# One gram matmul per sample on its column set, and a PSUM bank for each group of transposes

## The chip, the cores and the metric

The kernel runs on one core of one Trainium2 chip. Its time is the device time of one execution in microseconds (us). Names of engines are those of the profile: PE is TensorE's matmuls, PEld its weight loads, DVE is VectorE, ACT is ScalarE, POOL is GpSimd, SP is SyncE. "Tile" means a block of 128 samples throughout.

## What is computed

A recommendation model over 2048 samples: 26 embedding rows of 64 values a sample, gathered from tables, and one dense embedding from a two-layer network; all dot products between pairs of these 27 vectors; then four dense layers.

```python
B, NF, D, V, NDENSE = (2048, 26, 64, 12500, 13)
h = jax.nn.relu(dense @ dw1 + db1)
dense_emb = jax.nn.relu(h @ dw2 + db2)
sparse_emb = emb_tables[f_ids, sparse_idx]
emb = jnp.concatenate([dense_emb[:, None, :], sparse_emb], axis=1)
inter = jnp.einsum('bfd,bgd->bfg', emb, emb)
iu0, iu1 = jnp.triu_indices(emb.shape[1], k=1)
pairs = inter[:, iu0, iu1]
z = jnp.concatenate([emb.reshape(emb.shape[0], -1), pairs], axis=1)
z = jax.nn.relu(z @ ow1 + ob1)
z = jax.nn.relu(z @ ow2 + ob2)
z = jax.nn.relu(z @ ow3 + ob3)
return z @ ow4 + ob4
```

`inter` is the gram of a sample: 27 x 27 dot products, of which 351 are used. All is in 32-bit floats.

## The kernel before

The samples are worked through in 16 tiles of 128, each on the 128 partitions. The program is written by hand, a list of instructions for each engine with semaphores between them; what stands in an engine's list is done in that order. A tile passes through these steps:

- **Gather.** POOL issues one indirect gather for each of the 26 features of a tile (L292), 128 rows of 64 values, into `emb`, a ring of four tiles. For ten of the tiles (`OWN`) the last feature is fetched row by row by SP and ACT instead (`fetch`, L241), so POOL issues 406 gathers in all. Before the first gather of tile t it waits until tile t-2 has been transposed, its hidden layer turned (`h1_turned`) and its gram made (`gram_done`, L288).
- **Transposes.** PE transposes two features at a time (128 x 128) in four groups of 4, 4, 4 and 1 (`GROUPS`, `transposes`, L686) into `tr_ps`, which has two banks of PSUM: groups 0 and 2 share one and groups 1 and 3 the other, so groups 2 and 3 wait until the slots of groups 0 and 1 have been copied. ACT takes groups 0 and 2 out of PSUM, DVE groups 1 and 3: once as features (`evac_features`) and once regrouped (`group_slots`) into `slots`, ordered by sample.
- **First layer.** PE multiplies the features by `ow1` (`features1`, L743) into `l1_ps`.
- **Gram.** A sample's number within its tile is set times 32, plus half times 16, plus j: four sets of 32, two halves of 64 partitions, j from 0 to 15. Before, one matmul serves one j and one half for all four sets at once (`gram`, L725): the 128 weight columns are four sets of 32 slots, the 108 moving columns four sets of 27, so of the 128 x 108 results only the four blocks on the diagonal are wanted. It is made in two parts, `gram(t, 0)` at the end of tile t's round and `gram(t, 1)` behind the first transposes of tile t+1. DVE and ACT copy each set's block into `gram_c` (`gram_copies`, L362 and L507, two copies for each engine and half), and DVE transposes that in 32 x 32 blocks (`turn_gram`, L374), so that each sample's gram lies on the sample's partition.
- **Pairs.** ACT extends and picks the 351 pairs (`pick_pairs`, L519), PE turns them (`turn_pairs`, L717), DVE copies them (`pairs_copy`, L350), and PE adds their part to the first layer (`pairs1`, L762). Then come the relu, the turn of the hidden layer (`turn_hidden1`, L771; the matmul of L774) and its copy.
- **Upper layers.** The three upper layers run on batches of up to four tiles (`BATCHES`); their stages (b, s) are spread over the rounds, one at the end of a round (`end_stage`) and in tiles 13 and 14 some in the middle (`mid_stages`). They borrow PSUM banks (`upper_ps`).

A round of PE for tile t before: `transposes(t, 0)`, `gram(t-1, 1)`, `features1(t, 0, 5)`, `turn_pairs(t-1)`, `pairs1(t-1)`, `transposes(t, 1)`, `turn_hidden1(t-1)`, `features1(t, 5, 9)`, `transposes(t, 2)` and `(t, 3)`, `features1(t, 9, 14)`, `gram(t, 0)`, and an upper stage.

The last tile (15) is written out by hand, with five groups of transposes (`LAST_GROUPS`). Its gram (`last_gram`, L802) was already different: the two upper sets are made by 64 x 64 matmuls into borrowed banks (L816) and copied into place by DVE and ACT (`move_twos`, L404 and L584); the two lower sets are made by one matmul a sample, 64 partitions by 32 weight columns and 27 moving columns, written to the set's own 32 partitions (L825). DVE then transposes all four out of PSUM (`turn_last_gram`, L411). Behind it PE runs the rest of the first layer with the weights as the stationary side (`last_features1`, the matmul of L854), then `turn_last_pairs` (L835), `last_pairs1` (L861) and the other layers.

A float32 matmul of the program appears in the trace as two passes, each with a weight load; a transpose as one.

## Time and profile before

| what | value |
|---|---|
| median of 3 runs | 532.12 us (531.58 to 532.66) |
| the profiled execution | 532.47 us |
| its span, first to last instruction | 530.4 us |
| mean granted TensorE clock | 0.928 |
| busy PE / PEld | 446.7 us / 237.3 us, 2262 instructions each |
| busy DVE / ACT | 155.2 us / 150.1 us |
| busy POOL | 385.6 us |

Busy times are shares of the whole span and cover stages with different limits. PE's matmuls are pipelined and their ends are modelled, so a high busy time doesn't say that PE is the limit. "Issue" in the profile is time in which an engine waited for nothing that the profile shows. The time beside the span, 532.47 - 530.4 = 2.07 us, lies around the program's instructions.

### The profile page before, as it was taken

Reading aid. Unit: us, or ns where it says so; the run is one execution under the profiler, and the core shown is the slowest. Engines: PE = TensorE matmul, PEld = TensorE weight load, DVE = VectorE, ACT = ScalarE, POOL = GpSimd, SP = SyncE. Lnnn points to the kernel's source line nnn. Section 1 sums busy time; section 2 is a strip of 40 time slices with the busy share of each in tenths; the row PEclk is TensorE's granted clock in tenths of the full one; section 3 lists DMA queues with packets and bytes.
Section 4 is the critical chain, followed back from the end, with each engine's and each line's share of the span. In section 5 each row is a group of like instructions: output and inputs, shape, how many; then the busy total and the mean of one; then the engine's idle time right before and its main releaser. Section 6 shows DMA issues by size and latency. Waiting matters only on the chain.

```text
span 530.4 us, 8428 instructions
## 1 busy us (share of the span) xinstructions
PE 446.7 (84%) x2262; PEld 237.3 (45%) x2262; DVE 155.2 (29%) x297; ACT 150.1 (28%) x337; POOL 385.6 (73%) x410
## 2 busy tenths in 40 slices
PE   5958968687786979988696997988979899998998
PEld 1325424353442534444352443535334354535687
DVE  2311503323141321423332132331422323251342
ACT  2403213231241312423231241323223231422442
POOL 5777777777777777777777777777777777777740
PEclk9998989889797997999899797999897899999999
DMA  8321131111111111111111111111111111111110
GB/s 266 112 46 27 29 80 27 28 27 28 29 27 29 27 29 30 26 30 27 29 30 26 28 28 29 29 27 31 26 28 29 25 29 25 28 27 25 29 22 3
DMA packets 19429, 19.56 MB, mean 37 GB/s; under 512 B 9760, under 2 KB 10787, under 8 KB 19369
## 3 DMA queue, kind: packets, MB, share of 16 engines
q0 software_dynamic: 12992, 13.33, 11.5%
q1 hardware_dynamic: 5202, 5.26, 3.2%
q10 hardware_dynamic: 1188, 0.44, 0.4%
q8 instruction: 18, 0.29, 0.2%
q14 instruction: 29, 0.24, 0.1%
HBM read 18.99 MB, written 0.01 MB: 36 GB/s over the span
## 4 chain that ended last, share of the span: by engine, by line
POOL 53%; PE 23%; issue 19%; DMA 3%; DVE 1%; ACT 1%; POOLq 0%
POOL emb L292 52%; PE l_ps L759 7%; PE gram_ps L738 3%; PE l_ps L767 3%; DMA emb<-table_dram,rows 2%; PE tr_ps L791 1%; PE l_ps L854 1%; PE gram_ps L854 1%; POOL own L292 1%; PE tr_ps L700 1%; PE gram_ps L791 1%; PE l_ps L750 1%; PE l_ps L774 1%; ACT h L533 1%; DVE pairs L352 1%
## 5 line engine op out<-in xcount | busy, mean ns | idle before, releaser
L292 POOL DMA_INDIRECT emb<-table_dram,rows x396 | 375.9, 949 | 123.8 <-issue 119.4
L759 PE MATMUL l_ps<-w_sb,feat 128*128 128x512 f32 x390 | 202.4, 668 | 3.7 <-ACT feat L496 2.7
L759 PEld LDWEIGHTS l_ps<-w_sb,feat 128*128 128x128 f32 x390 | 80.1, 216 | 107.5 <-issue 100.0
L371 DVE COPY gram_c<-gram_ps 32x432 f32<-32x432 f32 x60 | 36.6, 610 | 150.8 <-PE gram_ps L738 150.4
L700 PE MATMUL tr_ps<-ident_sb,emb 128*128 128x128 f32 x194 | 35.7, 308 | 51.3 <-DMA emb<-table_dram,rows 50.3
L738 PEld LDWEIGHTS gram_ps<-slots 64*128 64x128 f32 x960 | 58.5, 195 | 15.8 <-issue 13.4
L738 PE MATMUL gram_ps<-slots 64*128 64x108 f32 x960 | 63.9, 285 | 1.3 <-DVE gram_c L371 1.3
L700 PEld LDWEIGHTS tr_ps<-ident_sb,emb 128*128 128x128 f32 x194 | 25.0, 154 | 82.3 <-issue 68.1
L516 ACT COPY gram_c<-gram_ps 32x432 f32<-32x432 f32 x60 | 30.5, 509 | 104.9 <-PE gram_ps L738 104.3
L338 DVE COPY feat<-tr_ps 128x512 f32<-128x512 f32 (+1 forms) x32 | 15.7, 492 | 141.1 <-PE tr_ps L700 141.0
L496 ACT COPY feat<-tr_ps 128x512 f32<-128x512 f32 (+1 forms) x32 | 18.5, 577 | 128.8 <-PE tr_ps L700 128.0
L767 PE MATMUL l_ps<-w1p_sb,pairs 118*128 118x512 f32 x90 | 42.6, 609 | 9.8 <-DVE pairs L352 9.8
L504 ACT COPY slots<-tr_ps 64x256 f32<-64x256 f32 (+1 forms) x128 | 50.4, 394 | 1.1
L347 DVE COPY slots<-tr_ps 64x256 f32<-64x256 f32 (+1 forms) x124 | 43.0, 347 | 1.3
L533 ACT ACTIVATE h<-l_ps 128x512 f32<-128x512 f32 x15 | 9.0, 597 | 68.8 <-PE l_ps L767 68.8
L767 PEld LDWEIGHTS l_ps<-w1p_sb,pairs 118*128 118x128 f32 x90 | 15.9, 189 | 27.8 <-issue 15.3
L378 DVE STREAM_TRANSPOSE gram_b<-gram_c 128x864 f32<-128x864 f32 x15 | 28.1, 1871 | 0.8
L791 PE MATMUL tr_ps<-h1t,w_sb 128*128 128x512 f32 x48 | 22.1, 603 | 0.0
L352 DVE COPY pairs<-tr_ps 118x384 f32<-118x384 f32 x15 | 8.4, 558 | 34.7 <-PE tr_ps L721 34.7
L750 PE MATMUL l_ps<-w1d_sb,dense_e 64*128 64x512 f32 x30 | 18.4, 698 | 0.0
L522 ACT COPY gram_b<-gram_b 128x169 f32<-128x169 f32 x15 | 5.0, 334 | 28.4 <-DVE gram_b L378 28.4
L791 PEld LDWEIGHTS tr_ps<-h1t,w_sb 128*128 128x128 f32 x48 | 8.7, 189 | 9.6 <-issue 9.1
(114 smaller groups left out, 219.9 us busy)
## 6 DMA issues: line engine op xcount, KB each, us to landing
own<-table_dram SPq DMA_DIRECT2D x896, 0.2 KB
emb<-table_dram,rows POOLq DMA_INDIRECT x396, 2.5
own<-table_dram ACTq DMA_DIRECT2D x384, 0.2 KB
w_sb<-ow_dram SPq DMA_DIRECT2D x3, 1024.0 KB, 8.9
w1p_sb<-ow_pairs_dram SPq DMA_DIRECT2D x1, 708.0 KB
w_sb<-ow_dram SPq DMA_DIRECT2D x1, 512.0 KB
w_sb<-ow_dram SPq DMA_DIRECT2D x1, 256.0 KB, 11.8
idx_raw<-idx_dram ACTq DMA_DIRECT2D x1, 208.0 KB, 6.6
```

The lines of the kernel that those rows point to most:

```text
L292: pool.indirect_dma_start(out=pair_of(t, c // 2)[:, c % 2 * D:(c % 2 + 1) * D], out_offset=None, in_=table, in_offset=bass.IndirectOffsetO ...
L347: last = nc.vector.tensor_copy(slots[t % 2][h * D:(h + 1) * D, :, :, base:base + b - a], src[:, h])
L371: last = nc.vector.tensor_copy(dst, src)
L378: nc.vector.transpose(gram_b[t % 2][:, 0:SLOTS, :], gram_c[:].rearrange("p i g -> p g i")).then_inc(gram_turned, 1)
L504: last = nc.scalar.copy(slots[t % 2][h * D:(h + 1) * D, :, :, base:base + b - a], src[:, h])
L516: last = nc.scalar.copy(dst, src)
L700: last = nc.tensor.transpose(tr_ps[:, n % 2, (k - a) * P:(k - a + 1) * P], pair_of(t, k), ident_sb[:])
L738: mm = nc.tensor.matmul(gram_ps[:, bank, r * GCOLS:(r + 1) * GCOLS], x.rearrange("p c f -> p (c f)"), x[:, :, 0:SLOTS], start=True, stop=True)
L750: nc.tensor.matmul(l1_ps[t % 2][:], dense_e[:, t * P:(t + 1) * P], w1d_sb[:], start=True, stop=False)
L759: nc.tensor.matmul(l1_ps[t % 2][:], feat[t % 2][:, n - 1, :], w1_sb[:, n - 1, :], start=False, stop=False)
L767: mm = nc.tensor.matmul(l1_ps[t % 2][:], pairs[t % 2][:, c, :], w1p_sb[:, c, :], start=False, stop=c == PC - 1)
L791: mm = nc.tensor.matmul(upper_ps(b, s)[:, 0:n], w2_sb[:, k, s * P:(s + 1) * P], h1t[b % 2][:, k, 0:n], start=(k == 0), stop=(k == M1 - 1))
```

## The change

Every tile now has the gram that only the lower sets of the last tile had: one matmul for each sample, on the 32 partitions of its set, into two banks, one for each half; `gram(t)` is made in one piece at the end of the round, and `gram(t-1, 1)` is gone from the next one. DVE transposes it straight out of PSUM, and `gram_c` and all `gram_copies` are gone, as is the special gram of the last tile with `move_twos`. The two banks that this frees go to `tr_ps`, which has a bank for each group of transposes; the turned pairs share the bank of group 3. Waits follow: groups 2 and 3 no longer wait for the slots of groups 0 and 1, group 3 waits for the copy of the pairs, the gram waits for DVE's turn of the gram before. `turn_pairs(t-1)` moves up on PE to the place of the half gram, and on ACT `pick_pairs(t-1)` moves up ahead of `evac_features(t, 0)`. Upper stages of the last batches borrow other banks.

```diff
-        tr_ps = psum("tr_ps", [P, 2, CHUNK])
-        gram_ps = psum("gram_ps", [P, SETS, CHUNK])
+        tr_ps = psum("tr_ps", [P, NG, CHUNK])
+        gram_ps = psum("gram_ps", [P, 2, CHUNK])
...
+        def bank(t, n):
+            return (0, 1, 0, 1, 3)[n] if t == LAST else n
...
-                return gram_ps[:, 2 + s, :]
+                return gram_ps[:, s, :]
             if b == 4:
-                return l1_ps[0][:] if s == 1 else gram_ps[:, 3, :]
+                return (l1_ps[0][:], gram_ps[:, 0, :], gram_ps[:, 1, :], l1_ps[0][:])[s]
             return tr_ps[:, 1, :]
...
+        def turned(c):
+
+            return tr_ps[0:PR, NG - 1, (c + 1) * P:(c + 2) * P]
...
-                        pool.wait_ge(gram_done, 2 * t - 2)
+                        pool.wait_ge(gram_done, t - 1)
...
             def turn_gram(t):
-                dve.wait_ge(gram_copied, 4 * t + 4)
+                dve.wait_ge(gram_done, t + 1)
                 if t >= 2:
                     dve.wait_ge(pairs_picked, t - 1)
-                nc.vector.transpose(gram_b[t % 2][:, 0:SLOTS, :],
-                                    gram_c[:].rearrange("p i g -> p g i")).then_inc(gram_turned, 1)
+                src = gram_ps[:].rearrange("p h (j g) -> p g (h j)", g=QUAD)[:, 0:SLOTS, :]
+                nc.vector.transpose(gram_b[t % 2][:, 0:SLOTS, :], src).then_inc(gram_turned, 1)
...
             for t in range(LAST):
                 if t >= 1:
-                    gram_copies(t - 1, 0)
                     if end_stage(t - 1):
                         upper_act(*end_stage(t - 1))
+                    pick_pairs(t - 1)
                 evac_features(t, 0)
                 group_slots(t, 0)
                 if t >= 1:
-                    gram_copies(t - 1, 1)
-                    pick_pairs(t - 1)
                     hidden1(t - 1)
...
             def transposes(t, n):
                 a, b = GROUPS[n]
-                if n >= 2:
-                    pe.wait_ge((slots_act, slots_dve)[n % 2], 2 * t + 1)
...
-                if n == 2 and t >= 1:
+                if n == 3 and t >= 1:
                     pe.wait_ge(pairs_in, t)
...
-            def gram(t, half):
-                if half == 0:
+            def gram(t):
+                if t == LAST:
+                    pe.wait_ge(slots_act, 2 * LAST + 4)
+                    pe.wait_ge(slots_dve, 2 * LAST + 3)
+                else:
                     pe.wait_ge(dense_slot, t + 1)
                     pe.wait_ge(slots_act, 2 * t + 2)
                     pe.wait_ge(slots_dve, 2 * t + 2)
-                    if t == 14:
-                        pe.wait_ge(upper_out, out_count((3, 1)))
-                if 2 * t + half > 0:
-                    pe.wait_ge(gram_copied, 4 * t + 2 * half)
-                for j in range(half * HALF // 2, (half + 1) * HALF // 2):
-                    for h in range(2):
-                        x = slots[t % 2][h * D:(h + 1) * D, j]
-                        bank, r = 2 * h + j // SETS % 2, j % SETS
-                        mm = nc.tensor.matmul(gram_ps[:, bank, r * GCOLS:(r + 1) * GCOLS],
-                                              x.rearrange("p c f -> p (c f)"), x[:, :, 0:SLOTS],
-                                              start=True, stop=True)
+                if t >= 1:
+                    pe.wait_ge(gram_turned, t)
+                if t >= 14:
+                    pe.wait_ge(upper_out, out_count((3, 1) if t == 14 else (4, 2)))
+                for j in range(HALF):
+                    for c in range(SETS):
+                        for h in range(2):
+                            x = slots[t % 2][h * D:(h + 1) * D, j, c]
+                            mm = nc.tensor.matmul(gram_ps[c * QUAD:(c + 1) * QUAD, h, j * QUAD:j * QUAD + SLOTS],
+                                                  x, x[:, 0:SLOTS], start=True, stop=True)
                 mm.then_inc(gram_done, 1)
...
                 transposes(t, 0)
                 if t >= 1:
-                    gram(t - 1, 1)
+                    turn_pairs(t - 1)
                 features1(t, 0, 5)
                 if t >= 1:
-                    turn_pairs(t - 1, 2 * t + 1)
                     pairs1(t - 1)
...
                 last_features1(11, 12, (0, 1))
-            last_gram()
+            pe.wait_ge(dense_slot, LAST + 1)
+            gram(LAST)
             last_features1(11, 12, (2, 3))
```

Three places show the new order. First PE, from the end of tile 10's round into tile 11's (`feat` are features for the first layer, `slots` the regrouped ones for the gram, `pairs` the picked pairs, `w1d` the dense part). Before:

```order
L759 MATMUL l_ps<-w_sb,feat 128x512 x5
L738 MATMUL gram_ps<-slots 128x108 x16
L796 MATMUL tr_ps<-h,w_sb 128x512 x2
L700 MATMUL tr_ps<-ident_sb,emb 128x128 x4
L738 MATMUL gram_ps<-slots 128x108 x16
L750 MATMUL l_ps<-w1d_sb,dense_e 128x512
L759 MATMUL l_ps<-w_sb,feat 128x512 x4
L721 MATMUL tr_ps<-ident_sb,pairs_b 118x128 x3
L767 MATMUL l_ps<-w1p_sb,pairs 128x512 x3
```

And the same place of the changed kernel, whose line numbers differ (L690 is `features1`, L670 the gram, L729 the upper layer, L631 the transposes, L651 the turn of the pairs, L698 `pairs1`):

```order
L690 MATMUL l_ps<-w_sb,feat 128x512 x5
L670 MATMUL gram_ps<-slots 32x27 x128
L729 MATMUL tr_ps<-h,w_sb 128x512 x2
L631 MATMUL tr_ps<-ident_sb,emb 128x128 x4
L651 MATMUL tr_ps<-ident_sb,pairs_b 118x128 x3
L681 MATMUL l_ps<-w1d_sb,dense_e 128x512
L690 MATMUL l_ps<-w_sb,feat 128x512 x4
L698 MATMUL l_ps<-w1p_sb,pairs 128x512 x3
```

The half gram behind the transposes is gone, the whole gram stands ahead of the upper layer, and the turn of the pairs has moved up from behind the features to the place of the half gram.

Second ACT at the same place, from the upper layer's `hidden3` (ACTIVATE into `h`) to the relu of tile 10's hidden layer. Before:

```order
L516 COPY gram_c<-gram_ps 32x2x216 x2
L544 ACTIVATE h<-tr_ps,bias_sb 128x512
L496 COPY feat<-tr_ps 128x512
L504 COPY slots<-tr_ps 64x64x4 x4
L516 COPY gram_c<-gram_ps 32x2x216 x2
L522 COPY gram_b<-gram_b 128x13x13
L528 COPY pairs_b<-gram_b 128x351
L533 ACTIVATE h_0<-l_ps 128x512
```

Now (L469 and L475 are the pick):

```order
L491 ACTIVATE h<-tr_ps,bias_sb 128x512
L469 COPY gram_b<-gram_b 128x13x13
L475 COPY pairs_b<-gram_b 128x351
L455 COPY feat<-tr_ps 128x512
L463 COPY slots<-tr_ps 64x64x4 x4
L480 ACTIVATE h_0<-l_ps 128x512
```

The gram copies are gone, and the pick of tile 10's pairs stands ahead of the copies of tile 11's first group.

Third PE at the end, from the last transpose (`own`) to the turn of the pairs. Before, of the 32 rows that alternate between the two 64 x 64 shapes' banks the first and the last:

```order
L713 MATMUL tr_ps<-ident_sb,own 128x128
L800 MATMUL gram_ps<-h,w_sb 1x128
L854 MATMUL l_ps<-feat,w_sb 128x128 x2
L816 MATMUL tr_ps<-slots 64x54
L816 MATMUL l_ps<-slots 64x54
...
L816 MATMUL gram_ps<-slots 64x54
L816 MATMUL tr_ps<-slots 64x54
L825 MATMUL gram_ps<-slots 32x27 x64
L854 MATMUL gram_ps<-feat,w_sb 128x128 x2
```

And now:

```order
L644 MATMUL tr_ps<-ident_sb,own 128x128
L733 MATMUL l_ps<-h,w_sb 1x128
L759 MATMUL l_ps<-feat,w_sb 128x128 x2
L670 MATMUL gram_ps<-slots 32x27 x128
L759 MATMUL tr_ps<-feat,w_sb 128x128 x2
```

32 matmuls of 64 x 54 and 64 of 32 x 27 have become 128 of 32 x 27; what stands around them is the same but for the banks.

## Rows read from the trace of the kernel before

**Rows 1.** The page's costliest groups: count, busy us, mean ns, idle us before with releaser.

```profile
L292 POOL DMA_INDIRECT emb<-table_dram,rows x396 | 375.9, 949 | 123.8 <-issue 119.4
```

**Rows 2.** Waits of POOL: us in total, times, longest us.

```profile
POOL emb L292 <- issue: 119.4, 391, 0.3
POOL emb L292 <- PE l_ps L774: 1.2, 4, 0.3
```

**Rows 3.** Timeline of POOL: start us, us; first gather, tile 12's first, the last.

```profile
3.69 1.08 POOL L292 DMA_INDIRECT emb<-table_dram,rows  x1 [3.23 <-DVE rows L315]
...
386.65 0.95 POOL L292 DMA_INDIRECT emb<-table_dram,rows  x1 [0.30 <-issue]
...
511.72 0.95 POOL L292 DMA_INDIRECT own<-table_dram,rows  x1 [0.30 <-issue]
```

**Rows 4.** Timeline of PE and ACT, from tile 10's round into tile 11's.

```profile
361.95 2.04 PE L738 MATMUL gram_ps<-slots 64*128 64x108 f32 x32
363.92 1.98 PE L796 MATMUL tr_ps<-h,w_sb 128*128 128x512 f32 x4
367.55 0.66 PE L700 MATMUL tr_ps<-ident_sb,emb 128*128 128x128 f32 x4 [1.65 <-DMA emb<-table_dram,rows]
368.14 2.77 PE L738 MATMUL gram_ps<-slots 64*128 64x108 f32 x32
382.50 0.66 PE L774 MATMUL l_ps<-ident_sb,h 128*128 128x128 f32 x4 [0.25 <-ACT h L533]
...
365.94 0.69 ACT L544 ACTIVATE h<-tr_ps,bias_sb 128x512 f32<-128x512 f32 x1 [0.88 <-PE tr_ps L796]
374.11 0.33 ACT L522 COPY gram_b<-gram_b 128x169 f32<-128x169 f32 x1 [2.13 <-DVE gram_b L378]
374.47 0.79 ACT L528 COPY pairs_b<-gram_b 128x351 f32<-128x351 f32 x1
```

**Rows 5.** Groups by line and shape, columns as in Rows 1.

```profile
L371 DVE COPY gram_c<-gram_ps 32x432 f32<-32x432 f32 x60 | 36.6, 610 | 150.8 <-PE gram_ps L738 150.4
L516 ACT COPY gram_c<-gram_ps 32x432 f32<-32x432 f32 x60 | 30.5, 509 | 104.9 <-PE gram_ps L738 104.3
L378 DVE STREAM_TRANSPOSE gram_b<-gram_c 128x864 f32<-128x864 f32 x15 | 28.1, 1871 | 0.8
```

**Rows 6.** Timeline of PE in the last tile (L816: first and last of 64).

```profile
514.38 0.30 PE L713 MATMUL tr_ps<-ident_sb,own 128*128 128x128 f32 x1
515.55 0.26 PE L816 MATMUL tr_ps<-slots 64*64 64x54 f32 x1
...
517.41 0.22 PE L816 MATMUL tr_ps<-slots 64*64 64x54 f32 x1
517.56 1.28 PE L825 MATMUL gram_ps<-slots 64*32 64x27 f32 x128
518.77 0.71 PE L854 MATMUL gram_ps<-feat,w_sb 128*128 128x128 f32 x4
...
521.10 0.38 PE L835 MATMUL tr_ps<-ident_sb,pairs_b 128*118 128x128 f32 x2
```

**Rows 7.** Timeline of DVE and ACT behind the last gram.

```profile
518.89 1.08 DVE L411 STREAM_TRANSPOSE gram_b<-gram_ps 128x864 f32<-128x864 f32 x1 [0.48 <-PE gram_ps L825]
520.29 0.45 DVE L423 COPY pairs_b<-gram_b 128x169 f32<-128x169 f32 x1
...
520.00 0.51 ACT L593 COPY pairs_b<-gram_b 128x182 f32<-128x182 f32 x1 [1.76 <-DVE gram_b L411]
```

**Rows 8.** Page and windows (last three columns: granted clock, DMA share, GB/s).

```profile
PE 446.7 (84%) x2262; PEld 237.3 (45%) x2262; DVE 155.2 (29%) x297; ACT 150.1 (28%) x337; POOL 385.6 (73%) x410
...
q8 instruction: 18, 0.29, 0.2%
...
518.10:518.30 0.20, 0.20 (x46) 0.20 (x36) 0.20 (x2) 0.14 (x1) 0.00 (x0) 1.00 0.30 82
...
522.25:522.45 0.20, 0.20 (x4) 0.20 (x4) 0.00 (x0) 0.00 (x0) 0.00 (x0) 1.00 0.30 82
```

More of the change, by code:

```diff
@@ L343, in group_slots @@
                 for half, base in ((0, a), (1, NP + a)):
-                    src = tr_ps[half * D:(half + 1) * D, n % 2, 0:(b - a) * P].rearrange(
+                    src = tr_ps[half * D:(half + 1) * D, bank(t, n), 0:(b - a) * P].rearrange(
                         "p (k c h j) -> p h j c k", k=b - a, h=2, j=HALF)
@@ L396, in evac_half @@
                 a, b = LAST_GROUPS[n]
-                src = tr_ps[0:D, n % 2, 0:(b - a) * P].rearrange("p (k c) -> p k c", c=P)
+                src = tr_ps[0:D, bank(LAST, n), 0:(b - a) * P].rearrange("p (k c) -> p k c", c=P)
                 nc.vector.tensor_copy(feat[LAST % 2][0:D, a:b, :], src).then_inc(feat_dve, 1)
-            def move_twos():
-                for part in range(2):
-                    dve.wait_ge(last_two, 2 * part + 2)
-                    for h in range(2):
-                        last = nc.vector.tensor_copy(*two_move(h, part, 3))
-                last.then_inc(last_moved, 1)
-            def turn_last_gram():
-                dve.wait_ge(gram_done, 2 * LAST + 1)
-                dve.wait_ge(last_moved, 2)
-                src = gram_ps[:, 0:2, :].rearrange("p k (j g) -> p g (k j)", g=QUAD)[:, 0:SLOTS, :]
-                nc.vector.transpose(gram_b[LAST % 2][:, 0:SLOTS, :], src).then_inc(gram_turned, 1)
             def pick_high_pairs():
@@ L464, in _ @@
             evac_features(15, 4)
[L465 to L466 removed]
+            turn_gram(LAST)
             pick_high_pairs()
@@ L576, in evac_half @@
                 a, b = LAST_GROUPS[n]
-                src = tr_ps[D:P, n % 2, 0:(b - a) * P].rearrange("p (k c) -> p k c", c=P)
+                src = tr_ps[D:P, bank(LAST, n), 0:(b - a) * P].rearrange("p (k c) -> p k c", c=P)
                 nc.scalar.copy(feat[LAST % 2][D:P, a:b, :], src).then_inc(feat_act, 1)
-            def move_twos():
-                for part in range(2):
-                    act.wait_ge(last_two, 2 * part + 2)
-                    for h in range(2):
-                        last = nc.scalar.copy(*two_move(h, part, 2))
-                last.then_inc(last_moved, 1)
             def pick_low_pairs():
@@ L662, in _ @@
             result(4)
-            move_twos()
             pick_low_pairs()
@@ L699, in transposes @@
                 for k in range(a, b):
-                    last = nc.tensor.transpose(tr_ps[:, n % 2, (k - a) * P:(k - a + 1) * P], pair_of(t, k),
+                    last = nc.tensor.transpose(tr_ps[:, bank(t, n), (k - a) * P:(k - a + 1) * P], pair_of(t, k),
                                                ident_sb[:])
@@ L903, in _ @@
                 features1(t, 9, 14)
-                gram(t, 0)
+                gram(t)
                 if end_stage(t):
                     upper(*end_stage(t), 2 * t + 2)
-            gram(14, 1)
+            transposes(15, 0)
+            turn_pairs(14)
             upper(3, 3, 30)
-            transposes(15, 0)
             last_features1(0, 5)
-            turn_pairs(14, 31)
             pairs1(14)
@@ L918, in _ @@
             upper(4, 1, 31)
-            pe.wait_ge(pairs_in, 15)
+            pe.wait_ge(slots_act, 2 * LAST + 1)
             last_transposes(2)
```

120 lines of the change are left out of this document (23 added, 97 removed).

## The prediction, as put on record before the changed kernel ran

> **What bounds the kernel now.** I read the costliest groups first, then the waits of POOL, then POOL's timeline. The groups put one line far ahead in length: 396 indirect gathers of L292 at 949 ns each, with 119.4 us of "issue" idle between them [rows 1]. The waits say that this idle is no waiting: 391 gaps of at most 0.3 us for issue, and four gaps of the same 0.3 us that are written down to TensorE [rows 2]. So the gathers go out as a train, one each 1.25 us. The train starts at 3.69 us, and its last gather (number 406, the `own` one of tile 15) ends at 511.72 + 0.95 = 512.67 [rows 3]. Nothing on TensorE, VectorE or ScalarE holds it up, so 96.7% of the 530.4 us span is a count of gathers times their pitch, and the change touches neither.
>
> What is left is the tail from 512.67 to 530.4, 17.7 us: the last gather lands, TensorE transposes it at 514.38 [rows 6], and then the last tile runs through gram, pairs and four layers with little to hide behind. Time can be won or lost in two ways only: in this tail, or by making POOL wait.
>
> **Could POOL come to wait?** It waits for three counts before a tile's first gather; the latest of them is `h1_turned` of the tile two before (its gram and its transposes are done earlier in the round). Tile 12 begins at 386.65 [rows 3], and the turn it needs (L774) ends at 382.50 + 0.66 = 383.16 [rows 4]: 3.5 us to spare, the least that I found of the 14 tiles that wait. In that round the change takes a half gram of 2.77 us out from between the transposes of tile 11 and its features, and adds the other half to the gram before, ahead of the upper layer. It also moves `turn_pairs` forward, right behind `transposes(t, 0)`, where TensorE must now wait for a chain of other engines. The gram of tile 10 starts at 361.95 [rows 4]. At 2.38 us (below) it ends at 364.33. DVE's transpose costs 1.08 us if it is as quick from PSUM as the last tile's, 1.87 if it is as slow as the others [rows 5, 7]: I take 1.08, since the operands are those of L411, and it ends by 365.5. ScalarE now has `hidden3` ahead of the pick: the upper layer starts 0.4 us later than the 363.92 of before, so `hidden3` ends near 365.94 + 0.4 + 0.69 = 367.0, and the two pick copies (0.33 and 0.79) end near 368.2 [rows 4]. TensorE is done with the first transposes at 367.55 + 0.66 = 368.2, the start of which is set by a landing gather. So the new wait is about zero, at most 0.8 us with the slow transpose, and `evac_features(11, 0)`, now behind the pick on ScalarE, can start as soon as the transposes are done, as it does before. The row fetches that ScalarE issues keep their places behind the slot copies, and SP's queue is not touched. The half gram that is gone outweighs both: `turn_hidden1` comes some 2 us earlier and POOL's spare grows to over 5 us. I cost the whole middle at nothing.
>
> **The change part by part.** *Tiles 0 to 14.* A tile's gram was 64 TensorE matmul instructions (32 matmuls, each in two passes) in two halves of 2.04 us, up to 2.77 at the lower clock [rows 4]. It becomes 128 matmuls, 256 instructions of 64x32 weights and 27 columns. These exist already: 128 of them (L825) make the end of the last tile's gram, on two of the four column sets, in 1.28 us [rows 6]. The first start to the last end is 127 steps and one duration of 0.19, so a step is (1.28 - 0.19) / 127 = 8.6 ns. What a step costs with all four sets in turn no row shows. Bounds: if the positions of the array (a half of the rows by a set) are what limits, eight of them give half a step, 4.3 ns; at the far end stands the step of the 64x64 pieces L816, 64 starts from 515.55 to 517.41 [rows 6], 29.5 ns. I take 8.6: same shape, and only the number of sets differs. The Trainium skill ("TensorE: Matmul & The Clock Gate", "Wait — 56ns, not 53.3ns?") says that starts never come closer than about 25 ns; the 8.6 ns of L825 disagree, and a gram by that rule would be 255 x 0.025 + 0.19 = 6.6 us, the tail 3.3 us longer.
>
> A gram is then 255 x 0.0086 + 0.19 = 2.38 us against 2 x 2.04: 1.7 us less in each of 15 tiles, 25 us of TensorE. Four gram copies a tile go from DVE (36.6 us in all) and four from ScalarE (30.5), and DVE's transpose may save 0.8 us a tile [rows 5]. All of it lies beside the train of gathers and gives nothing. A bank for each transpose group drops the wait of groups 2 and 3 for the slot copies; what is late next is the gather that they transpose. Group 3 now waits for `pairs_in` as group 2 did, and the gram for the turn of the gram before: both are done half a round earlier. Nothing again.
>
> *The last tile.* Up to the gram nothing moves: the landing sets 514.38, and the one transpose, the result matmul and half a feature group lead to 515.55. Before: 64 instructions of L816, then 128 of L825, ending at 517.56 + 1.28 = 518.84, so 3.29 us [rows 6]. Now: 256 of L825's kind, 2.38 us, ending at 517.93. Saved: 0.91. Both engines' copies of the two upper sets (`move_twos`) go too; they ended before the gram did, so their removal is worth nothing.
>
> Behind the gram two strands run beside each other. DVE transposes (518.89, 1.08) and picks until 520.74, ScalarE picks until 520.51 [rows 7]. TensorE does the rest of the features from 518.77 and reaches `turn_last_pairs` at 521.10 without idling [rows 6]. TensorE is last, by 0.36 us. Both strands move with the gram's end, so the order stays and the 0.91 us arrives whole at the result.
>
> The sum: the profiled execution took 532.47, so 532.47 - 0.91 = 531.56. The median of the three runs, 532.12, is 0.35 below that execution, so **531.2 us** on the median. A measurement of this kernel tells from no change about 0.2%, 1.06 us; 0.91 is just inside.
>
> **The rivals.**
>
> *Positions overlap further (0.20).* The step falls to 4.3 ns, the gram is 255 x 0.0043 + 0.19 = 1.29 us, 2.00 saved: 530.1. For it: 128, 64 and 32 weight columns in two, two and four positions stepped 57 (2.04 us, 32 instructions, less 0.27 for one), 29.5 and 8.6 ns [rows 4, 6], which is 114, 59 and 34 ns for each position, nearly in proportion. Against: eight positions ask for an instruction each 2.2 ns, faster than any row. The Trainium skill ("TensorEngine Tiling (Array Packing)", "Tiling Modes") says that 64x32 tiles are eight independent ones; by that alone this rival would be the forecast. No run here shows eight.
>
> *The code comes late (0.17), which ends on the other side.* Place: the same gram, now 512 instructions with the weight loads. TensorE's 4524 instructions came as 18 packets of 16 KB, 251 each [rows 8]: the gram is two packets in 2.4 us. The nearest two in the tail stand at 518.1 and 522.3, 4.15 us apart [rows 8], and nothing shows TensorE waiting for one. A wait of 0.5 us leaves 0.4 saved, 531.7; at 0.91 the gain is gone; past 2 us the kernel is slower by 0.2%. If packets can come no closer than 4.15 us, the second half of the gram (1.1 us) ends 5.25 us after the start: 1.96 lost, 534.1. Most of this chance, 0.12, I give to the small wait, as a packet needs under 4 us only by what the rows happen to show.
>
> *The lower clock reaches the tail (0.05).* TensorE now idles more ahead of it. The granted clock is 1.00 in both stretches of the tail [rows 8], which is 2.4 GHz; in the round above, after an idle stretch until 367.55, the half gram took 2.77 for 2.04 [rows 4]. At half the clock gram and features of the tail, 2.38 + 2.33, would double: 535.9. Against: tile 15's gathers keep TensorE at work up to 514.
>
> *The sets do not overlap (0.03).* With four sets in turn the step falls back to the 29.5 ns of L816: 7.7 us for the gram, 4.4 lost, 536.5. Against it stand the 8.6 ns, which need two sets beside each other. The page's 25 ns would be this rival at 535.4.
>
> **How the numbers follow.** The forecast has 0.55, alone 530.8 to 531.6. Faster by over 0.2% is below 531.06: the overlap rival (0.19 of its 0.20) and the third of the forecast's own spread that lies there (0.17): 0.36. Slower by over 0.2% is above 533.2: 0.05 of late code, 0.04 of the clock, 0.03 of no overlap: 0.12. The rest, 0.52, is within 0.2%. The range runs from 530.0, below the overlap rival, to 532.6, past the small code wait; about 0.1 is left out.
>
> **What would show it.** Right: the last gather still ends at 512.6 to 512.7, all POOL gaps are 0.3 us, the last gram starts near 515.5, lasts 2.3 to 2.5 us, and `turn_last_pairs` follows 2.3 us after its end without idling. A gram of 1.3 us shows the first rival; gaps between its starts with a code packet in them the second; a clock under 1 behind 514 the third. Wrong altogether: a POOL gap over 0.3 us, or a tail whose change is not the gram's.

## The result, and the profile after

| | before | after |
|---|---|---|
| median of 5 runs each, same chip | 532.12 us (531.3 to 532.66) | 539.12 us (538.59 to 541.74) |
| the profiled execution, its span | 532.47, 530.4 us | 541.74, 539.6 us |
| mean granted clock | 0.928 | 0.902 |

The ratio is 1.0145 (95% interval 1.0121 to 1.017): 7 us slower, where I had forecast 0.9 us faster and a range that ended at 532.6. The profiled execution of the change is the slowest of its five.

POOL did what was forecast. These are its waits and the last row of its timeline in the kernel after (columns as in [rows 2, 3]):

```profile
POOL emb L281 <- issue: 119.3, 391, 0.3
POOL emb L281 <- PE l_ps L705: 1.2, 4, 0.3
```
```profile
510.61 0.94 POOL L281 DMA_INDIRECT own<-table_dram,rows  x1 [0.30 <-issue]
```

No gap is above 0.3 us, and the last gather ends at 511.55, 1.1 us earlier than in the profiled execution before. That is not the change's doing: two runs of the kernel before with a few matmuls added at the start (shift_6, shift_26 below) have the last gather start at 510.56 and 510.76. The whole loss, and this 1.1 more, stands behind it. On the page the chain that ended last has changed hands (the first line is the page of before), and the code queue q8 carries 41 packets for 18 [rows 8]:

```profile
POOL 53%; PE 23%; issue 19%; DMA 3%; DVE 1%; ACT 1%; POOLq 0%
```
```profile
q8 instruction: 41, 0.67, 0.5%
...
PE 55%; POOL 19%; issue 11%; ACT 6%; ACTq 5%; DMA 3%; DVE 1%; POOLq 0%
...
L670 PE MATMUL gram_ps<-slots 64*32 64x27 f32 x4096 | 62.4, 201 | 19.3 <-issue 13.8
```

The waits of PE (us in all, times, longest; the first line is from before) hold two new ones and a large third, and the wait for gathers has shrunk from 50.3 to 17.6 us:

```profile
PE tr_ps L700 <- DMA emb<-table_dram,rows: 50.3, 25, 6.2
```
```profile
PE tr_ps L651 <- ACT pairs_b L475: 18.4, 13, 2.0
PE tr_ps L631 <- DMA emb<-table_dram,rows: 17.6, 7, 4.9
PE l_ps L690 <- ACT feat L455: 15.2, 11, 2.0
PE gram_ps L670 <- issue: 13.8, 29, 2.5
```

L670, the gram, waits 29 times for "issue", which is for nothing that the profile shows; nine of these waits are over 0.5 us and make up 10.0 of the 13.8. The tail in PE's timeline, to be held against [rows 6]:

```profile
519.34 0.27 PE L644 MATMUL tr_ps<-ident_sb,own 128*128 128x128 f32 x1
...
520.49 1.56 PE L670 MATMUL gram_ps<-slots 64*32 64x27 f32 x163
...
524.58 1.17 PE L670 MATMUL gram_ps<-slots 64*32 64x27 f32 x93 [2.53 <-issue]
525.68 1.22 PE L759 MATMUL tr_ps<-feat,w_sb 128*128 128x128 f32 x4
...
530.11 0.63 PE L741 MATMUL tr_ps<-ident_sb,pairs_b 128*118 128x128 f32 x2
```

Three losses can be read off. TensorE comes to the own transpose at 519.34 for 514.38, **5.0 us** late. The gram lasts until 525.75, 5.26 us for 3.29, **2.0** more, and 2.53 of it is one pause in mid-gram. The features behind it take from 525.68 to 530.11, 4.43 us for the 2.33 of [rows 6], **2.1** more: their groups of four last 1.06 us where they lasted 0.61. The granted clock goes with it (windows: length, PE busy, PEclk, DMA share, GB/s): 0.50 is the lower level, 1.2 GHz, where [rows 8] had 1.00.

```profile
525.00:530.00 5.00, 5.00 (x87) 0.50 0.02 3
```

The first 163 matmuls took 1.56 us, (1.56 - 0.19) / 162 = 8.5 ns a step. The forecast's 8.6 was right; the pause it did not have.

### The profile page after: what moved, and what is told of

The parts are those of the page before. It is cut to its first block, busy times and chain, and to the rows that moved or that the text cites. A ratio compares the mean times of both kernels' runs of the same rounds, so it can differ in the third digit from the quotient of the medians.

```text
span 539.6 us, 14126 instructions
## 1 busy us (share of the span) xinstructions
PE 452.8 (84%) x5206; PEld 236.0 (44%) x5206; DVE 104.9 (19%) x233; ACT 116.9 (22%) x273; POOL 384.7 (71%) x410
## 3 DMA queue, kind: packets, MB, share of 16 engines
q1 hardware_dynamic: 5202, 5.26, 3.2%
## 4 chain that ended last, share of the span: by engine, by line
PE 55%; POOL 19%; issue 11%; ACT 6%; ACTq 5%; DMA 3%; DVE 1%; POOLq 0%
PE l_ps L690 21%; POOL emb L281 18%; PE gram_ps L670 9%; PE l_ps L698 6%; PE tr_ps L724 6%; ACTq L235 5%; PE l_ps L681 3%; DMA emb<-table_dram,rows 2%; PE tr_ps L729 2%; ACT pairs_b L475 1%; PE l_ps L759 1%; PE tr_ps L759 1%; ACT h L480 1%; PE tr_ps L651 1%; ACT feat L455 1%
## 5 line engine op out<-in xcount | busy, mean ns | idle before, releaser
L690 PE MATMUL l_ps<-w_sb,feat 128*128 128x512 f32 x390 | 198.6, 659 | 16.1 <-ACT feat L455 15.2
L690 PEld LDWEIGHTS l_ps<-w_sb,feat 128*128 128x128 f32 x390 | 78.4, 211 | 119.6 <-issue 97.4
L670 PE MATMUL gram_ps<-slots 64*32 64x27 f32 x4096 | 62.4, 201 | 19.3 <-issue 13.8
L670 PEld LDWEIGHTS gram_ps<-slots 64*32 64x32 f32 x4096 | 50.7, 109 | 40.5 <-issue 39.8
L463 ACT COPY slots<-tr_ps 64x256 f32<-64x256 f32 (+1 forms) x128 | 50.3, 393 | 1.1
L631 PE MATMUL tr_ps<-ident_sb,emb 128*128 128x128 f32 x194 | 34.2, 301 | 18.7 <-DMA emb<-table_dram,rows 17.6
L356 DVE STREAM_TRANSPOSE gram_b<-gram_ps 128x864 f32<-128x864 f32 x16 | 17.3, 1083 | 155.8 <-PE gram_ps L670 155.8
L631 PEld LDWEIGHTS tr_ps<-ident_sb,emb 128*128 128x128 f32 x194 | 25.9, 154 | 46.2 <-issue 28.8
L698 PE MATMUL l_ps<-w1p_sb,pairs 118*128 118x512 f32 x90 | 41.1, 592 | 0.0
L724 PE MATMUL tr_ps<-h1t,w_sb 128*128 128x512 f32 x48 | 30.7, 798 | 0.0
L698 PEld LDWEIGHTS l_ps<-w1p_sb,pairs 118*128 118x128 f32 x90 | 17.0, 190 | 21.1 <-issue 21.1
L651 PE MATMUL tr_ps<-ident_sb,pairs_b 128*118 128x128 f32 x45 | 9.5, 327 | 18.4 <-ACT pairs_b L475 18.4
L681 PE MATMUL l_ps<-w1d_sb,dense_e 64*128 64x512 f32 x30 | 21.9, 816 | 0.0
L724 PEld LDWEIGHTS tr_ps<-h1t,w_sb 128*128 128x128 f32 x48 | 11.9, 259 | 14.8 <-issue 14.6
L469 ACT COPY gram_b<-gram_b 128x169 f32<-128x169 f32 x15 | 4.9, 327 | 61.8 <-DVE gram_b L356 61.8
L651 PEld LDWEIGHTS tr_ps<-ident_sb,pairs_b 128*118 128x118 f32 x45 | 5.4, 155 | 22.3 <-ACT pairs_b L475 22.3
```

Of the source, the lines that this page charges most:

```text
L463: last = nc.scalar.copy(slots[t % 2][h * D:(h + 1) * D, :, :, base:base + b - a], src[:, h])
L631: last = nc.tensor.transpose(tr_ps[:, bank(t, n), (k - a) * P:(k - a + 1) * P], pair_of(t, k), ident_sb[:])
L651: mm = nc.tensor.transpose(turned(c), pairs_b[t % 2][:, c * PR:(c + 1) * PR], ident_sb[:])
L670: mm = nc.tensor.matmul(gram_ps[c * QUAD:(c + 1) * QUAD, h, j * QUAD:j * QUAD + SLOTS], x, x[:, 0:SLOTS], start=True, stop=True)
L681: nc.tensor.matmul(l1_ps[t % 2][:], dense_e[:, t * P:(t + 1) * P], w1d_sb[:], start=True, stop=False)
L690: nc.tensor.matmul(l1_ps[t % 2][:], feat[t % 2][:, n - 1, :], w1_sb[:, n - 1, :], start=False, stop=False)
```

## The experiments

Two theories stood. **A**: the new order (pairs turned and picked earlier) makes TensorE late in the rounds. **B**: the 512 instructions of a gram run faster than their code arrives; the pauses, and the lower clock behind them, are the loss. The kernel before was run beside every group of runs, with medians of 531.8 to 532.2.

**turn_late: the order undone, the gram kept.**

```
  transposes(t, 0)
- turn_pairs(t - 1)
  features1(t, 0, 5)
+ turn_pairs(t - 1)
  pairs1(t - 1)
```
On ScalarE `pick_pairs(t - 1)` goes back behind `group_slots(t, 0)`, and tile 15 likewise.

> The change in full, but TensorE turns the pairs of tile t-1 behind the five feature matmuls of tile t again, and ScalarE picks them behind the evacuation and grouping of tile t's first group, as before the change. In the changed kernel TensorE reaches tile 15's own transposes at 519.34 us where it reached them at 514.38 before, and it waits 18.4 us in all for the picked pairs and 15.2 us for features in the rounds. Theory A (the new order makes TensorE late): those waits go, tile 15's own transposes start by about 515.5, the time falls by 3 to 5 us, to 534 to 536. Theory B (the 512 instructions of a gram run dry of code, and TensorE is late through the grams themselves and the lower clock behind them): the grams stay at 3.8 to 5.4 us, own transposes stay past 518, the time moves by less than 1.5 us, 537.6 to 540.

Measured: 537.95 (535.01 to 541.45 in 4 runs), ratio 1.0108 (1.005 to 1.0167). The waits for picked pairs are gone, but others stand in their place, and the grams still wait:

```profile
PE tr_ps L631 <- DMA emb<-table_dram,rows: 33.4, 15, 5.7
PE gram_ps L670 <- issue: 13.4, 23, 2.5
PE l_ps L698 <- DVE pairs L341: 9.8, 15, 0.7
```

The own transpose came at 517.69, 1.65 us earlier than in the change, where A had 515.5 and B a time past 518. By this run the order may be worth a little over 1 us, within the spread; it is not the loss.

**gram_again: four more grams behind the end, alone on the chip.**

```
  last_layer4()
+ pe.wait_ge(last_y, 1)
+ for again in range(4):
+     gram(LAST)
```

> The change, and behind the last result four more grams of tile 15 one after the other (2048 instructions for TensorE, 4 times 256 passes), with no wait between them and nothing else running; their results are not used. It measures a gram by itself. By the step of 8.4 to 8.6 ns they take 4 times 2.2, 8.8 us at the full clock. Theory B (code supply): a pause in each, 4 to 5.5 us for each, 16 to 22 us for the four, and code packets of 16 KB beside every pause. If the pauses in the rounds came from the gathers instead (their instructions running on GpSimd beside a gram), these four have none, and take 8.8 to 10 us.

Measured: 566.43 in a single execution. PE's timeline shows the four grams by themselves:

```profile
536.21 2.05 PE L670 MATMUL gram_ps<-slots 64*32 64x27 f32 x220 [0.45 <-ACT y L565]
540.43 1.62 PE L670 MATMUL gram_ps<-slots 64*32 64x27 f32 x127 [2.18 <-issue]
544.48 1.50 PE L670 MATMUL gram_ps<-slots 64*32 64x27 f32 x128 [2.43 <-issue]
547.93 1.69 PE L670 MATMUL gram_ps<-slots 64*32 64x27 f32 x127 [1.95 <-issue]
...
559.62 1.51 PE L670 MATMUL gram_ps<-slots 64*32 64x27 f32 x128 [2.44 <-issue]
563.35 0.66 PE L670 MATMUL gram_ps<-slots 64*32 64x27 f32 x39 [2.22 <-issue]
```

This is the clearest picture of the case. TensorE runs 128 matmul instructions, which with their weight loads are 256, one 16 KB packet, and then stands for about 2.2 us, seven times, with no other engine at work. From 540.43 to 563.35 six blocks start, 3.82 us each. All four take 27.8 us, above both theories' numbers: I had expected a pause for each gram and not for each half. The code packets came as expected, one for each pause: between 536 and 564 us q8 carries seven of 16 KB, and each starts 2.3 to 2.6 us before the block behind the pause. Theory B stands, with a number: **in grams back to back, a block starts about 3.8 us after the block before it started**. The last gram of the change fits it. Its border stands behind 163 matmuls, the border before that 128 earlier, 0.30 us into the gram, at 520.79; 3.82 later is 524.61, and the row says 524.58. It isn't a law for every border: in the change, counted from the borders of tiles 12 and 14, two fall into tile 13's gram, at 460.71 and 462.65, only 1.9 us apart, and there is no pause. There a packet had started at 459.27, before the first of the two, while TensorE was still at its features.

The Trainium skill ("Advanced Engine Details and Errata", "ISA Cache") speaks of lines of 256 instructions and of only two of them, which agrees with blocks of 128 matmuls; that the same list gives TensorE 128 KB, which would be eight such lines, does not show in seven pauses of about 2 us. Where the Trainium skill calls the cost of crossing a 16 KiB boundary "mostly hidden" ("Runtime: NRT & Kernel Launch", "Instruction fetch mechanics") the rows differ: each crossing in these grams costs 2 to 2.4 us.

**half_code: the same columns with half the instructions.**

```
- for j in range(HALF):
+ for j in range(0, HALF, 2):
...
-     x = slots[t % 2][h * D:(h + 1) * D, j, c]
-     mm = nc.tensor.matmul(gram_ps[c * QUAD:(c + 1) * QUAD, h, j * QUAD:j * QUAD + SLOTS],
-                           x, x[:, 0:SLOTS], start=True, stop=True)
+     x = slots[t % 2][h * D:(h + 1) * D, j:j + 2, c]
+     to = gram_ps[c * QUAD:(c + 1) * QUAD, h, j * QUAD:(j + 2) * QUAD].rearrange(
+         "p (j g) -> p j g", g=QUAD)[:, :, 0:SLOTS]
+     mm = nc.tensor.matmul(to, x[:, 0], x[:, :, 0:SLOTS], start=True, stop=True)
```

> The change, but every matmul of the grams streams two samples' columns (54 of them) past the first one's weights: the same columns and the same places written, with half the instructions (256 in place of 512 for a gram). The products of every second sample are then not its own. Four grams in a row have shown a block of 256 instructions to come about 3.8 us after the block before it started to run, so Theory B says: with 256 instructions for a gram at most a short pause is left, a gram is 2.3 to 3.2 us, the last one about 2.4, the lower clock behind it goes, TensorE keeps up in tiles 12 to 14 and the time falls by 6 to 8 us, to 531 to 533, which is what I had forecast for the change. Theory A (the order in the rounds) leaves TensorE late: no more than 2 us less than the change, above 537. If the cost is in writing to four positions, and not in the supply of instructions, the columns are as many and the time stays at 538 to 540.

Measured: **530.07**, ratio 0.9964 (0.9947 to 0.998), 9.05 us less than the change and faster than before, a little below B's range. The last gram takes 1.42 us without a pause, less than B's 2.4 as well, PE again waits for gathers in most rounds, and the chain belongs to POOL:

```profile
514.26 1.42 PE L672 MATMUL gram_ps<-slots 64*32 64x54 f32 x128
```
```profile
PE tr_ps L631 <- DMA emb<-table_dram,rows: 74.1, 30, 5.8
PE tr_ps L651 <- ACT pairs_b L475: 10.6, 8, 1.5
```
```profile
POOL 70%; issue 24%; PE 3%; DMA 2%; POOLq 0%; DVE 0%; ACT 0%
```

The columns are as many and go to the same places, so it is not the writing to four positions. The order of the change is still in this kernel, and its wait for the pick (10.6 us, eight times) costs nothing that the end sees. As the main cause, theory A falls.

**late_half: the old order beside it.**

> Half the instructions as in the run before it, and the pairs turned behind the feature matmuls again, in the order of the kernel before. Theory B: the order costs nothing once TensorE has time, within 0.5 us of that run, 531 to 533. Theory A: the order alone has a price beside the code, 1 to 2 us less than that run.

Measured: 529.88, ratio 0.9955 (0.9936 to 0.9974). By the medians the same as half_code: once the code is out of the way the order has no price.

**half_rounds and half_last: where the 9 us stand.** The edit of half_code, in tiles 0 to 14 alone, and in tile 15 alone.

> Half the instructions in the grams of tiles 0 to 14 (two samples' columns past the first one's weights, so every second sample's products are not its own), the full 512 in tile 15. It splits the 9 us between the rounds and the tail. Theory B: the rounds are in time, TensorE reaches tile 15's gram by 514 to 515.5, and only the tail pays: a pause of 2 to 2.7 us in the last gram and 1.6 to 2.1 us for features at the lower clock, so 3.5 to 5 us over the run with half the instructions everywhere: 533.5 to 535. If the loss were the tail's alone, the time stays near 539; if it were the rounds' alone, it falls to 530 to 531.

> The other part: the full 512 instructions in tiles 0 to 14, half of them in tile 15. Theory B: TensorE reaches tile 15's gram some 5 us late, at 519 to 521, as in the change, but that gram takes 1.4 us and the clock behind it stays: 4 to 5.5 us less than the change, 533.5 to 535.5. If the loss were the tail's alone, 530 to 531; if the rounds' alone, near 539.

Measured: 534.62 (ratio 1.0039, 1.0024 to 1.0054) and 535.22 (1.006, 1.0037 to 1.0083). Both as Theory B had it. Over half_code the full code costs 4.55 us in the tail and 5.15 in the rounds; the two make 9.7, the whole 9.05. Not all of it is waiting: a gram of 256 matmuls without a pause would be 255 x 0.0085 + 0.19 = 2.36 us, half_code's is 1.42, so 0.9 of the tail's 4.55 are the matmuls themselves. The timelines of PE, first of half_rounds, then of half_last:

```profile
514.02 1.56 PE L673 MATMUL gram_ps<-slots 64*32 64x27 f32 x163
517.84 0.98 PE L673 MATMUL gram_ps<-slots 64*32 64x27 f32 x93 [2.26 <-issue]
```
```profile
518.57 1.42 PE L673 MATMUL gram_ps<-slots 64*32 64x54 f32 x128
```

The one begins in time and pauses; the other begins 4.3 us behind half_code's 514.26 and runs through, and the clock behind it stays at 1.00 (518.0 to 523.5).

**before_last_new: the tail of the change on the kernel before.** Tile 15's gram as in the change (4 sets on their own partitions, no `move_twos`), the rest as before.

> The kernel before, with tile 15's gram alone done the new way: 256 passes of 32 columns on the sets' own partitions, no copies. The rounds are untouched, so own transposes start at 514.4. The sum of my prediction gives 2.38 us for the gram and 0.9 us less, 531.2. Theory B gives a pause of 1 to 2.7 us inside the gram and a lower clock behind it: gram 4 to 5.3 us, time 533.5 to 536. Theory A, where the loss is the order in the rounds alone: within 0.5 us of before, or faster by up to 0.9.

Measured: 534.48, ratio 1.0063 (1.0037 to 1.0088): 2.7 us slower, with the pause and the lower clock in place (0.71 in the window from 520 to 525):

```profile
514.59 1.97 PE L790 MATMUL gram_ps<-slots 64*32 64x27 f32 x211
518.53 0.58 PE L790 MATMUL gram_ps<-slots 64*32 64x27 f32 x45 [1.97 <-issue]
```

The border falls behind 211 matmuls here, so the pause is elsewhere in the gram, and the gram takes 4.52 us.

**last_old: the other way round, the change with the old last gram.**

> The change in tiles 0 to 14, but tile 15's gram computed as before the change: two sets together in a matmul to 64 partitions, two sets at their place, and four copies. Theory B (a gram of 512 instructions runs dry of code, and the clock then falls): the last gram goes from 5.26 back to 3.3 to 4 us and the features behind it from 4.43 towards 2.4, and the time falls by 2.5 to 4 us, to 535 to 536.6. Theory A (lateness through the order in the rounds is the whole loss, and in the tail the gram's pause is covered): the tail starts at 519.3 as in the changed kernel, and the time stays within 1 us of 539.1.

Measured: 539.34 (537.36 to 541.37), ratio 1.0124 (1.0086 to 1.0162): nothing gained, against Theory B's number. The old gram, 384 instructions, does not run through here either. A border now falls into its second part:

```profile
525.04 1.03 PE L731 MATMUL gram_ps<-slots 64*32 64x27 f32 x98
527.11 0.45 PE L731 MATMUL gram_ps<-slots 64*32 64x27 f32 x30 [1.04 <-issue]
```

and the gram, from 523.03 on, takes 4.5 us in place of 3.29. In the trace B's share of the tail is there all the same: the features behind the gram take 2.34 us at a clock of 1.00, and from the gram's start to the turn of the pairs it is 6.79 us for 9.62 in the change, 2.8 less. It is used up because the gram began 2.5 us later than in the profiled execution of the change. Of this, 1.2 stand in the gathers, which ran that much later (the last starts at 511.79 for 510.61), and the rest is lost between the grams of tiles 13 and 14, where the clock was 0.66 from 470 to 475 and the change's 1.00 from 469 to 474. Why the median of four executions shows no gain, one trace can't say. What it taught is that the old gram of [rows 6] runs without a pause because of where its borders lie. That was tried next.

**shift_26 and shift_6: the kernel before with its borders moved,** by 26 matmuls and, as a control, by 6.

```
  pe.wait_ge(ident_in, 16)
+ for n in range(26):
+     nc.tensor.matmul(l1_ps[1][:, 0:1], ident_sb[:], ident_sb[:, 0:1], start=True, stop=True)
```

> The kernel before, unchanged but for 26 matmuls of one column at the start of TensorE's program, where it waits for loads anyway; their results are overwritten. They are 104 instructions, so every later border between two code packets of 256 falls 104 instructions earlier in the program. By the packets' times a border now falls about 168 instructions into the last gram of the kernel before (384 instructions) and the next one behind its end; moved by 104, two borders fall inside it, some 64 and 320 instructions in, and the block between them runs in about 1.9 us. Theory B: a pause of 1 to 2 us opens inside the last gram, with the lower clock behind it, and the time rises by 1.5 to 3.5 us over before, to 533.6 to 535.6. If the place of the borders does not matter, it stays within 0.5 us of before.

> The same with 6 such matmuls, 24 instructions: the borders fall about 144 and 400 instructions into the last gram, the second still behind its end. Theory B: no pause, within 0.5 us of before, 531.5 to 532.6; it is the control for what added matmuls cost by themselves. If added instructions at the start cost time in themselves, it is slower by a quarter of what the run with 26 loses.

Measured: 532.93 (ratio 1.0014, 1.0002 to 1.0025) and 532.65 (1.0015, 1.0005 to 1.0024). The pause came where it was expected, inside the gram, for 26. For 6 none was expected, and a short one came at the border behind the gram, in the features (the first row is cut off by the window's edge; the gram's first 94 matmuls run from 516.56):

```profile
516.82 0.74 PE L827 MATMUL gram_ps<-slots 64*32 64x27 f32 x64
518.49 0.47 PE L827 MATMUL gram_ps<-slots 64*32 64x27 f32 x34 [0.94 <-issue]
```
```profile
518.24 0.39 PE L856 MATMUL l_ps<-feat,w_sb 128*128 128x128 f32 x2
519.20 0.49 PE L856 MATMUL l_ps<-feat,w_sb 128*128 128x128 f32 x2 [0.58 <-issue]
```

The price did not: the pauses are under 1 us, the clock stays at 1.00 behind both, and the two times do not differ. Both are 0.5 to 0.75 us above the kernel before beside them (532.18), the control as much as the run with 26. So the place of a pause follows the count of instructions, as B says, but one of this size has no price that these runs can tell.

**last_woven: slow matmuls put into the gram.** before_last_new, with the ten feature matmuls that follow the gram put between its steps of j.

```
+ if 3 <= j < 3 + len(rest):
+     last_features1(*rest[j - 3])
```

> The kernel before with tile 15's gram alone new, and the ten feature matmuls that stood behind that gram put between its samples 3 to 12, one behind each. The same instructions in all, but the block of 256 that ran in 1.1 us now holds some 2 us of slow matmuls. Theory B: the pause shrinks from 1.97 to 0.5 us or less, gram and features end at 514.6 + 2.2 + 2.1 + 0.5 = 519.4 or earlier with the clock at 1.00, against 523.2 without the weaving; behind it the turn and the picks take 2.2 us open, so the pairs are turned at 521.0 to 521.7, and the time is 532 to 533, 1.5 to 2.5 us less than 534.5. If the pause has nothing to do with what runs ahead of it, it stays at 2 us, and the time at 534 to 535.

Measured: 537.11, ratio 1.0107 (1.0082 to 1.0131): 2.6 us slower than before_last_new. The pause did go, and the clock stayed at 1.00, but the gram, begun at 514.38, ended 7.4 us later. From the timeline:

```profile
516.74 0.29 PE L790 MATMUL gram_ps<-slots 64*32 64x27 f32 x16
516.96 0.49 PE L821 MATMUL l_ps<-feat,w_sb 128*128 128x128 f32 x2
517.38 0.29 PE L790 MATMUL gram_ps<-slots 64*32 64x27 f32 x16
```

One step of j (eight samples, 16 matmuls in the trace) and one feature matmul take 517.38 - 516.74 = 0.64 us. By themselves they are 16 steps of 8.5 ns and two of 0.11 (a group of four in 0.45), 0.36. So each change from 64x32 pieces to the whole array and back costs about 0.28 us, and ten of them 2.8, more than the pause of 1.97. The Trainium skill ("TensorEngine Tiling (Array Packing)", "Key Properties") says that a change of tiling mode drains the engine; if that is what the rows show, this is its size here. Gram and features together end at 521.80, 1.4 us earlier than in before_last_new, but the gram itself ends 2.7 later, and the turn and the picks that ran beside the features there now stand open: PE waits 1.81 us for the picked pairs and turns them at 523.62 for 523.01. That is 0.6 us of loss in the trace, which is of the fastest of the four executions; where the median loses the other 2, no trace shows.

**gram_in_round: a gram beside gathers.** Tile 13's gram five times over.

> The change, with tile 13's gram computed five times over (2560 instructions) while GpSimd's gathers go on. Beside the four grams behind the end, where nothing else ran, it shows what a gather does to a gram. If each gather stops TensorE's instruction stream twice for 0.27 us, as the gaps in the grams of the rounds suggest, 128 passes take 1.1 us and 0.5 for each gather that falls in them, 1.6 to 2.2 us, while the period of a block stays near 3.8 us, since the pause for the code hides them: five grams 19 to 24 us. If gathers and code share a path, the period grows past 4.5 us and five grams take over 25 us.

Measured: 569.11 in a single execution; five grams in 32.4 us. That is above both numbers and decides nothing, since I had again counted one pause a gram for two; the time of a block and its period decide. Better than planned, the gathers stopped half-way through, as GpSimd ran into its wait for `h1_turned` (first POOL's timeline, then PE's):

```profile
479.21 0.94 POOL L281 DMA_INDIRECT own<-table_dram,rows  x1 [0.30 <-issue]
508.91 0.94 POOL L281 DMA_INDIRECT emb<-table_dram,rows  x1 [28.76 <-PE l_ps L705]
```
```profile
476.08 1.98 PE L670 MATMUL gram_ps<-slots 64*32 64x27 f32 x128 [1.75 <-issue]
479.81 1.50 PE L670 MATMUL gram_ps<-slots 64*32 64x27 f32 x128 [1.75 <-issue]
483.54 1.51 PE L670 MATMUL gram_ps<-slots 64*32 64x27 f32 x128 [2.22 <-issue]
486.99 1.51 PE L670 MATMUL gram_ps<-slots 64*32 64x27 f32 x128 [1.94 <-issue]
```

Beside gathers 128 matmuls take 1.98 us, without them 1.50, at the same clock of 0.50; the blocks start 3.5 to 4.0 us apart beside gathers (464.90, 468.90, 472.36, 476.08, 479.81) and 3.5 to 3.7 without. So gathers slow a gram, the pause for code absorbs most of what they take, and the code itself comes hardly later for them.

## Why the prediction was wrong

**The step that failed first is "I cost the whole middle at nothing"**, and under it the reading that the train of gathers bounds the kernel to its end. It does not, before the change either. The chain that ended last in the kernel before leaves POOL for good long before the last gather:

```profile
457.96 0.95 POOL emb L292
...
459.21 2.33 DMA emb<-table_dram,rows
...
461.58 0.66 PE tr_ps L700 x4
```

From 461.58 on no wait of TensorE for a gather shows; the row of 514.38 in [rows 6] has no idle time beside it, so "the landing sets 514.38" is not what the rows say. It was close all the same: the last gather starts at 511.72 and lands 2.4 us later, near 514.1, so TensorE's own work and the gathers ended within 0.3 us of each other, and TensorE had no slack for work added. POOL's spare says what keeps the gathers going. It does not say when TensorE gets to what they bring. In the tiles with most upper layers, 12 to 15, TensorE had nothing to spare, and there each us of its own counts. Both kernels last wait longer than 1 us for a gather in tile 12's transposes, which end at 420.98 before and 419.95 after; from there to the own transpose (windows: length, PE busy with its matmuls, clock):

```profile
420.98:514.38 93.40, 87.52 (x488) 0.98 0.12 27
```
```profile
419.95:519.34 99.39, 89.24 (x1063) 0.94 0.11 26
```

Six us more, 4.3 of them idle (99.39 - 89.24 less 93.40 - 87.52) and 1.7 busy, with the mean clock at 0.94 for 0.98. Of the idle time 2.7 us are pauses in the grams of tiles 12 and 14, and 3.5 are waits for picked pairs, where before 2.0 were waits for copied ones. By half_rounds and half_last the root is the code of the grams: with half of it in the rounds the lateness is gone.

The prediction had worked the middle out for one place, tile 10's gram into tile 11's round, and there it can be held against the rows:

```profile
366.35 0.65 PE L670 MATMUL gram_ps<-slots 64*32 64x27 f32 x53 [0.56 <-issue]
366.94 3.64 PE L729 MATMUL tr_ps<-h,w_sb 128*128 128x512 f32 x4
372.39 0.54 PE L651 MATMUL tr_ps<-ident_sb,pairs_b 128*118 128x128 f32 x3 [1.38 <-ACT pairs_b L475]
```

The gram, begun at 361.67, ended at 367.00 and not at 364.33; the upper layer behind it took 3.64 us for 1.98, at a clock of 0.50 from 367 to 370; and TensorE waited 1.38 us for the pick where "about zero" was forecast. `turn_hidden1` came at 382.53, as before (382.50), and not some 2 us earlier.

**"A gram is then 2.38 us" failed next, in the sum for the tail.** The step of 8.6 ns was right, measured at 8.5. But the time of a gram is not its steps. Of its 512 instructions one block of 256 always lies whole inside it, and in the last gram that block ran in 1.1 us (128 steps) where the next came 3.8 us after its start. The gram took 5.26 us.

**The rival "the code comes late" was the mechanism, and its worst case had the size**: "the second half of the gram ends 5.25 us after the start", from two packets 4.15 us apart [rows 8]. I gave that end 0.05, and most of the rival to a small wait, for want of a row in which TensorE waits. But 4.15 us between packets under slow work was the only row on supply, and no row showed packets closer. That 5.25 meets the measured 5.26 so closely is luck: it was 4.15 and a half gram of 1.1, and the row is 0.30 up to a border, 3.79 to the next and 1.17 behind it; in half_rounds the same gram took 4.80, in before_last_new 4.52. Two things were missing from its price. The lower clock behind the pause (2.1 us, half of what the tail lost) was priced as a rival of its own with the idle time ahead of the gram as its cause, when it came with the pause itself: half_last also reaches its last gram late (518.57), has no pause there and keeps 1.00. And the pause was priced in the last gram only, though tiles 0 to 14 run the same 512 instructions.

**Right**: POOL's gaps, and a train that the change does not delay; the 1.08 us of DVE's transpose from PSUM, which the groups after give as 1083 ns; that four sets in turn keep the step of two, 8.5 ns for 8.6; that the order costs and gives nothing, though only with the code out of the way (late_half against half_code); and that the pairs follow the gram's end through the features, without a wait. The sum without the pause was nearly sound too: less its pause, before_last_new's gram is 4.52 - 1.97 = 2.55 us for the forecast 2.38. What the change would bring with no pause at all no run shows; half_code is 2 us faster than before, but with half the matmuls. That the banks by themselves cost and give nothing was not tested.

**Not settled**: why last_old's median gained nothing and last_woven's lost more than its trace does, and whether the slower issue beside gathers has a price of its own in the grams that do not pause.

## What to carry to other kernels

Count instructions as well as columns: where an edit replaces few long matmuls by many short ones, set their running time against what the code needs to arrive, here 3.8 us for 256 instructions in grams back to back, and put the lower clock that came behind the pauses of 2 us in these tails into the price. Before costing work on an engine at nothing because another engine is the bound, follow the chain of waits from its end and see where it last leaves that other engine; behind that point the hidden engine is the bound. And look for the work in a stretch that runs without a pause only by where its borders happen to fall.

## What the hardware showed that was not expected

- Code for TensorE comes in blocks of 256 instructions. In grams back to back one block starts 3.4 to 4.2 us after the one before it started (gram_again, gram_in_round), with the core otherwise idle or not; where the packet had started earlier, a block of 1.9 us ran into the next without a pause (tile 13 of the change).
- Changing between 64x32 pieces and the whole array costs about 0.28 us for a change there and back, by a difference of rows (last_woven).
- GpSimd's gathers slow a gram on TensorE: 128 matmuls take 1.98 us beside them and 1.50 without, at one clock (gram_in_round). In an unpaused gram of the change (tile 13: 460.65 to 464.44, 3.8 us for what 256 steps do in 2.4) three gathers start, and five gaps of 0.22 to 0.29 us stand between its matmuls. What path they share no run shows.
- With 54 columns each, in half_code, the matmuls of the last gram (217 ns each) step (1.42 - 0.22) / 127 = 9.5 ns, against 8.5 with 27 columns: the step follows the instructions more than the columns.
